# Attention and mixture-of-experts kernel: bias product in fp32r over 96 rows, low part of x on GpSimd, new attention order and start

## The edit

In the expert pass the weighted bias becomes one fp32r product over 96 rows: `wfull` is written three times side by side, transposed to 96 rows, copied with rounding to fp32r by ACT, and DVE replaces the middle 32 rows by what the rounding lost; `b2_part` holds the high part of b2 twice and its low part once. This product moves from the end of a step to the next step, behind the first two products of the first layer. The subtraction that makes `xlo` moves from DVE to GpSimd. Orders on ACT, GpSimd and DVE change around these. In the attention pass PE gathers ahead of the odd transpose, puts both weighted sums of the second pair behind the projection, and does one transpose behind the second scores; DVE does the relations singly at other places and `aggregate` ahead of the maxima. At the start SP loads the ids of two groups ahead of and beside the table's store, ACT's queue takes the attention weights, and DVE does the presence test ahead of the relations. Twelve loads of b2 replace four.

```diff
-        b2_diag = sb("b2_diag", [GB * E, GB * C])
+        b2_diag = sb("b2_diag", [3 * GB * E, GB * C])
+        b2_part = sb("b2_part", [3 * GB * E, GB * C], F32R)
...
-        wfull = ring("wfull", [T, GB, E])
-        wT = ring("wT", [GB * E, T])
+        wfull = ring("wfull", [T, 3, GB, E])
+        wT = ring("wT", [3 * GB * E, T], F32R)
...
@@ SP, the start @@
-            for d in range(2):
-                sp.dma_start(qkv[:, :, d, :], w_qkv.rearrange("(c e) d -> e c d", e=DH)).then_inc(s_ld_att, 16)
...
-            sp.dma_start(b_out_bc[:], b_out.partition_broadcast(128)).then_inc(s_ld_att, 16)
...
+            load_ids(0, 0)
+            sp.wait_ge(s_emb, 1)
+            sp.dma_start(table.rearrange("(c p) n -> p c n", p=128), emb_tab[:]).then_inc(s_table, 16)
+            load_ids(1, 1)
+            sp.wait_ge(s_table, 16)
+            sp.wait_ge(s_start, 1)
+            load_rows(0, 0)
+            load_rows(1, 1)
             looped(sp, step, (2, NG))
@@ GpSimd @@
+            def x_low(g, r):
+                pool.wait_ge(b_xT, g + 1)
+                pool.wait_ge(b_xhi, g + 1)
+                ge(pool, bpe_l1, 4 * (g - 1))
+                pool.tensor_tensor(xlo[r][:], xT[r][:], xhi[r][:].bitcast(F32), ALU.subtract).then_inc(b_xs, 1)
...
-                pool.tensor_tensor(wfull[r][:], hmul[r][:], hot2[r][:], ALU.add).then_inc(b_w, 1)
+                pool.tensor_tensor(wfull[r][:], hmul[r][:].unsqueeze(1).broadcast_to([T, 3, GB, E]),
+                                   hot2[r][:].unsqueeze(1).broadcast_to([T, 3, GB, E]), ALU.add).then_inc(b_w, 1)
...
                     inverse_deviation(k - 1, opp)
+                if live(k + 2):
+                    add_output_bias(k + 2)
                 if live(k):
                     centre(k, par)
+                if live(k - 2):
+                    half_gap(k - 2, par)
+                if live(k):
                     squares(k, par)
                 if live(k - 2):
-                    half_gap(k - 2, par)
                     first_weight(k - 2, par)
                     hot_difference(k - 2, par)
-                if live(k + 2):
-                    add_output_bias(k + 2)
-                if live(k - 2):
                     spread_weight(k - 2, par)
                     all_weights(k - 2, par)
+                if live(k - 1):
+                    x_low(k - 1, opp)
@@ PE, attention step @@
                     dots(2 * a, 0, par, a)
-                if live(a - 1):
-                    turn(4 * a - 1, 1)
                 if live(k):
                     gather(k, par)
                 if live(a - 1):
-                    weigh(2 * a - 1, 2, opp, a - 1)
+                    turn(4 * a - 1, 1)
                 if live(k - 1):
                     turn_normalised(k - 1, opp)
                 if live(k):
                     project(k, par)
                 if live(a - 1):
+                    weigh(2 * a - 1, 2, opp, a - 1)
                     weigh(2 * a - 1, 3, opp, a - 1)
                 if live(a):
                     turn(4 * a, 0)
-                    turn(4 * a + 1, 1)
                 if live(k - 1):
                     keys(k - 1, opp, live(k))
                 if live(a):
                     dots(2 * a + 1, 2, par, a)
-                if live(a):
+                    turn(4 * a + 1, 1)
                     weigh(2 * a, 0, par, a)
@@ PE, expert step @@
-                pe.transpose(Wb[0:GB * E, 256:256 + T], wfull[r][:], ident[:]).then_inc(bpe_wT, 1)
+                pe.transpose(Wb[0:3 * GB * E, 256:256 + T], wfull[r][:], ident[:]).then_inc(bpe_wT, 1)
...
-                pe.wait_ge(b_wT, g + 1)
-                pe.matmul(Wb[:, 0:GB * C], wT[r][:], b2_diag[:], start=True, stop=True).then_inc(bpe_yb, 1)
+                pe.wait_ge(b_wlow, g + 1)
+                pe.matmul(Wb[:, 0:GB * C], wT[r][:], b2_part[:], start=True, stop=True).then_inc(bpe_yb, 1)
...
                     first_layer(k - 2, 1, par)
                 if live(k - 3):
+                    weigh_biases(k - 3, opp)
                     second_layer(k - 3, 0, opp)
...
-                if live(k - 2):
-                    weigh_biases(k - 2, par)
@@ ACT @@
+            for d in range(2):
+                act.dma_start(qkv[:, :, d, :], w_qkv.rearrange("(c e) d -> e c d", e=DH)).then_inc(s_ld_att, 16)
...
-            for b in range(GB):
-                act.dma_start(b2_diag[b * E:b * E + E, b * C:b * C + C], b2).then_inc(s_ld_ffn, 16)
+            for part in range(3):
+                for b in range(GB):
+                    row = (part * GB + b) * E
+                    act.dma_start(b2_diag[row:row + E, b * C:b * C + C], b2).then_inc(s_ld_ffn, 16)
...
                     activate(k - 2, 2, par)
+                    squash_gap(k - 2, par)
                     activate(k - 2, 3, par)
-                    squash_gap(k - 2, par)
...
-                    take_weights(k - 2, par)
                     activate(k - 2, 6, par)
                     activate(k - 2, 7, par)
+                    take_weights(k - 2, par)
@@ DVE @@
-            def x_low(g, r):
...
+            def weights_low(g, r):
+
+                mid = slice(GB * E, 2 * GB * E)
+                dve.wait_ge(b_wT, g + 1)
+                dve.tensor_tensor(wT[r][mid], Wb[mid, 256:256 + T], wT[r][mid].bitcast(F32), ALU.subtract).then_inc(b_wlow, 1)
...
-            relation(0, 0, 0)
-            relation(0, 0, 2)
             dve.wait_ge(s_shifted, 16)
             dve.tensor_scalar(present[:], shifted[:], 0.0, None, ALU.not_equal).then_inc(s_present, 1)
+            relation(0, 0, 0)
+            relation(0, 0, 1)
...
+            relation(0, 0, 2)
+            relation(0, 0, 3)
+            for b in range(GB):
+                relation(1, 1, b)
...
@@ DVE, attention step @@
                     maxima(2 * a, 1)
+                if live(k + 1) and not at(k, 0):
+                    relation(k + 1, opp, 0)
                 if live(k):
                     average(k, par)
                 if live(a - 1):
                     divide(2 * a - 1, 1)
                 if live(k):
-                    dve.wait_ge(s_h, k + 1)
-                if live(k + 1):
-                    relation(k + 1, opp, 0)
+                    statistics_ready(k)
+                if live(k + 1) and not at(k, 0):
+                    relation(k + 1, opp, 1)
                 if live(k):
                     statistics(k, par)
                     statistics_done(k)
+                if live(k + 1) and not at(k, 0):
+                    relation(k + 1, opp, 2)
+                if live(k):
+                    aggregate(k, par)
                 if at(k, 1):
                     split_expert_weights()
                 if live(a):
                     maxima(2 * a + 1, 0)
-                if live(k):
-                    aggregate(k, par)
-                if live(a):
                     maxima(2 * a + 1, 1)
-                if live(k + 1):
-                    relation(k + 1, opp, 2)
+                if live(k + 1) and not at(k, 0):
+                    relation(k + 1, opp, 3)
@@ DVE, expert step @@
                     route_rest(k - 2, par)
+                if live(k - 3):
+                    weights_low(k - 3, opp)
...
                     mix(k - 3, 1, opp)
+                    mix_sum(k - 3, 0, opp)
                 if live(k - 1):
                     route_logits(k - 1, opp)
-                    x_low(k - 1, opp)
                     route_top(k - 1, opp)
...
```

More of the change, by code:

```diff
@@ L230, in build_program @@
         s_heads2 = sem("a_heads2")
-        b_whalf = sem("b_whalf")
+        b_whalf, b_wlow, s_b2_part = sem("b_whalf"), sem("b_wlow"), sem("b2_part")
         s_store = [sem("store_a"), sem("store_b")]
@@ L240, in build_program @@
         HALVES = (0, 64)
-        FFN_LOADED = 16 * (11 + GB)
+        FFN_LOADED = 16 * (11 + 3 * GB)
         L, Y, Dp, Lg, Wb = (S[0], S[1], PT[0], PT[1]), O, M[1], M[0], M[1]
@@ L282, in _, with load_ids @@
             sp.dma_start(emb0[:], emb_ext[T:T + 1, :]).then_inc(s_ld_emb, 16)
-            for d in range(2):
-                sp.dma_start(qkv[:, :, d, :], w_qkv.rearrange("(c e) d -> e c d", e=DH)).then_inc(s_ld_att, 16)
[L285 to L289, removed]
-            sp.dma_start(b_out_bc[:], b_out.partition_broadcast(128)).then_inc(s_ld_att, 16)
[L292 to L297, removed]
+            def load_ids(k, par):
                 ge(sp, s_rel, k - 1)
@@ L301, in step, with load_rows @@
                   .then_inc(s_ids[par], 16)
+            def load_rows(k, par):
                 ge(sp, pe_p1, k - 1)
@@ L306, in step @@
                     sp.dma_start(pe_rows[par][:, b, :], table[bass.ds(first, T), :]).then_inc(s_rows[par], 16)
-            steps(step, 0, 2)
+            def step(k, par):
+                load_ids(k, par)
+                load_rows(k, par)
+            load_ids(0, 0)
[6 more added lines that the diff above has]
+            load_rows(1, 1)
             looped(sp, step, (2, NG))
@@ L548, in logits @@
```

(34 more changed lines are left out.)

## The program it belongs to

```
x: int32 ids (128, 128)                    # B=128 sequences, T=128 tokens, 64 channels
# 1. relation average of position embeddings
rel  = (x[b,i]==x[b,j]) * tril * mask;  norm = column sums of rel (1 where 0)
pe   = emb_table[pos_index(x)];  pe = pe / max(||pe||_over_tokens, 1e-12)
h    = einsum('bji,bjh->bih', rel / norm, pe @ W_in.T) + b_oah
# 2. attention, 4 heads of 64, per sequence
h    = h + softmax(q k^T / 8) v @ w_out.T + b_out      # q, k, v from layernorm(h)
# 3. eight experts, the two best weigh
xn   = layernorm(h) * gamma + beta
w    = softmax(top2(xn @ Wr + br)) spread over the 8 experts (0 elsewhere)
y    = sum_e w[e] * (gelu(xn @ W1[e] + b1[e]) @ W2[e] + b2[e])
out  = h + y
```

## Baseline

| | |
|---|---|
| time, median of 3 runs | 703.59 us (702.13 to 704.79) |
| profiled execution, its own time | 704.46 us |
| its span | 702.7 us |
| granted TensorE clock, mean | 0.985 |
| busy: PE / PEld / DVE / ACT / POOL | 652.0 / 498.9 / 595.0 / 494.6 / 289.7 us |
| share of the span: PE / PEld / DVE / ACT / POOL | 93 / 71 / 85 / 70 / 41 % |
| chain that ended last: PE / issue / DVE / ACT / POOL / DMA / SP queue | 70 / 9 / 9 / 5 / 4 / 1 / 1 % |

### Its profile

One profiled execution on the slowest core, in us unless ns is written; L12 is line 12 of the kernel. 1 busy time (PEld: TensorE's weight loads), 2 busy tenths in 40 slices (PEclk: granted clock), 3 DMA queues, 4 the chain that ended last, 5 costly groups with the idle time before them and its releaser, 6 DMA issues.

```text
span 702.7 us, 28260 instructions
## 1 busy us (share of the span) xinstructions
PE 652.0 (93%) x9473; PEld 498.9 (71%) x9473; DVE 595.0 (85%) x1983; ACT 494.6 (70%) x1187; POOL 289.7 (41%) x571
## 2 busy tenths in 40 slices
PE   1689999999999999999998599999999999999996
PEld 0557777677776777767776477877778778777875
DVE  3477888888888888888875559999999999999997
ACT  0068888878888788887888557776666677666672
POOL 1344534434344343443436534444444444444420
PEclk9999999999999999999999769999999999999999
DMA  5211111111111111111100000000000000000001
GB/s 114 72 43 42 43 37 47 47 37 41 37 47 44 39 42 37 46 42 40 29 3 1 1 2 18 15 15 15 15 14 9 15 15 15 15 15 15 16 18 25
DMA packets 45410, 20.77 MB, mean 30 GB/s; under 512 B 40610, under 2 KB 41250, under 8 KB 45378
## 3 DMA queue, kind: packets, MB, share of 16 engines
q1 hardware_dynamic: 42914, 19.67, 11.0%
q10 hardware_dynamic: 2416, 0.55, 0.4%
q0 software_dynamic: 48, 0.13, 0.1%
HBM read 16.05 MB, written 4.29 MB: 29 GB/s over the span
## 4 chain that ended last, share of the span: by engine, by line
PE 70%; issue 9%; DVE 9%; ACT 5%; POOL 4%; DMA 1%; SPq 1%; DVEq 1%; ACTq 0%; POOLq 0%
PE psO L666 17%; PE psS L655 8%; PE psT L515 8%; PE psS L506 7%; PE psT L655 6%; PE psO L528 5%; PE psM L596 5%; ACT prob L741 4%; DVE xn L1111 3%; PE psM L679 3%; PE psM L540 3%; PE psM L552 2%; DVE nmax L910 2%; PE psM L576 2%; PE psM L585 2%
## 5 line engine op out<-in xcount | busy, mean ns | idle before, releaser
L741 ACT ACTIVATE prob<-psS,nmax 128x128 f32<-128x128 f32 x512 | 139.5, 383 | 20.3 <-DVE nmax L910 20.2
L666 PEld LDWEIGHTS psO<-w_sb,hT 128*64 128x64 f32 x4096 | 126.0, 139 | 16.5 <-issue 11.2
L666 PE MATMUL psO<-w_sb,hT 128*64 128x64 f32 x4096 | 134.8, 225 | 0.8 <-DVE prod L991 0.8
L813 ACT ACTIVATE hT<-psS,b_sb 128x512 f32<-128x512 f32 x128 | 81.0, 687 | 66.2 <-PE psS L655 66.0
L910 DVE TENSOR_REDUCE nmax<-psS 128x4 f32<-128x512 f32 x128 | 86.4, 677 | 19.4 <-PE psS L506 19.4
L528 PE MATMUL psO<-u,probT 128*64 128x65 f32 x2048 | 88.1, 228 | 11.0 <-ACT probT L749 5.5
L528 PEld LDWEIGHTS psO<-u,probT 128*64 128x64 f32 x2048 | 71.6, 138 | 33.9 <-issue 20.1
L1001 DVE TENSOR_REDUCE yout<-prod 128x64 f32<-128x576 f32 x128 | 95.3, 746 | 0.1
L991 DVE TENSOR_TENSOR prod<-psO,wfull 128x512 f32<-128x512 f32 x128 | 87.6, 685 | 3.2 <-PE psO L666 3.2
L749 ACT COPY probT<-psT 128x512 f32<-128x512 f32 x128 | 78.2, 611 | 16.1 <-PE psT L515 15.9
L515 PE MATMUL psT<-ident,prob 128*128 128x128 f32 x512 | 77.2, 283 | 6.2 <-ACT prob L741 3.0
(11 more groups left out here) (141 smaller groups left out, 1222.8 us busy)
## 6 DMA issues: line engine op xcount, KB each, us to landing
ids<-x_ids SPq DMA_DIRECT2D x32, 256.0 KB, 3.1
pe_rows<-table SPq DMA_DIRECT2D x128, 48.0 KB, 1.7
out<-yout SPq DMA_DIRECT2D x32, 128.0 KB, 2.0
qkv<-w_qkv SPq DMA_DIRECT2D x2, 192.0 KB, 3.6
w_f<-w ACTq DMA_DIRECT2D x2, 128.0 KB
w_sb<-w ACTq DMA_DIRECT2D x1, 256.0 KB
table<-emb_tab SPq DMA_DIRECT2D x1, 96.0 KB, 3.9
x_int<-x_ids SPq DMA_DIRECT2D x1, 64.0 KB, 1.9
```

The source lines that it names most:

```text
L666: last = pe.matmul(Y[b % 2][t:t + 64].rearrange("p (c e) -> p e c", e=E)[:, e, :], hT[r][:, e, tok + t:tok + t + 64], w2_sb[:, e, :], star ...
L741: last = act.activation(prob[q][:, 2 * p + r, :], S[r][:, (2 * q + p) * T:(2 * q + p + 1) * T], ACT.Exp, bias=nmax[r][:, q, p:p + 1])
L813: act.activation(hT[r][:, e, :], L[e % 4][:], ACT.Gelu, bias=b1_sb[:, e:e + 1]).then_inc(b_gelu, 1)
```

## A guess before measuring

TensorE and VectorE were taken to bound the expert pass together, both running almost without a gap. 703.6 - 11 (expert pass) - 4 (start) + 3 (attention) = 691.6 us; predicted 691.5, 8 times in 10 between 681 and 700.

## Timing with the edit

New time over old: 1.0209, so slower.

The changed kernel took 718.71 us (717.04 to 720.07, median of 4 runs) against 704.19 us for the kernel before (702.13 to 705.1): ratio 1.0209, 95% interval 1.0177 to 1.0242. It is slower by 2.1%, clear of the noise, where 691.5 us was forecast.

What follows compares the result with a forecast made beforehand.

Steps and rivals of the forecast that it cites:

- the expert pass: -11 us: Expert pass: TensorE and VectorE each lose about 0.4 us a step; with 0.05 for the wider transpose, 0.35 over 32 steps.
- has room for the longer subtraction: Expert pass: GpSimd can take over the subtraction for the low part of x; no time was put on it.
- give up 0.69 us and take back 0.25: Expert pass, VectorE: loses the low part of x, gains a subtraction over 32 partitions; about 0.4 us less a step.
- 0.2 was forecast: Expert pass, TensorE: the fp32r bias product over 96 rows costs about 0.2 us instead of 0.62 for the fp32 one.
- The start (-4 us): Start of the kernel: the load of the ids, 3.93 us on the chain, leaves it.
- The attention (+3 us): Attention pass: between a gain and a loss of 0.3 us a step, a loss of 0.1 taken over 32 steps.
- The way to slower that was named: Late transposes cost 0.4 us in 32 attention steps (+13), new waits keep expert steps' length; about 712 us; slower 0.06.

## Review

### Why the prediction was wrong

**The main cause: VectorE operations with two operands in SBUF stood still while GpSimd worked.** In the changed kernel GpSimd's addition of the output bias (`resid`), its centring (`xc`) and its squares (`sq`) fall onto three small routing operations of VectorE, `hot`, `rest` and the second `rank` of a step. These took 0.48, 0.40 and 0.53 us on average instead of 0.19, 0.18 and 0.20, 0.84 us more in a step; the expert steps went from 9.10 to 9.98 us. With nothing changed but GpSimd's order, set back to the old one, the three were at 0.19 us again, the step at 9.20 us and the kernel at 697.3 us instead of 718.7. The 21 us between them are the cost of the collisions, and they are larger than the whole loss of 14.5 us.

The Trainium skill states the rule on its page SBUF — State Buffer, section Who interferes with whom: a VectorE instruction with two SBUF inputs contends with a GpSimd instruction that reads SBUF, and the one that comes second is blocked until the first is done; a reduction, or an instruction with at most one SBUF input outside the two-port modes, is not. The trace of the changed kernel agrees for these three: each stalled operation starts 0.02 to 0.04 us behind the GpSimd operation and ends 0.05 us behind its end, and a product that reads PSUM ran in 0.69 us, its usual length, beside the GpSimd addition that stalled `hot` in the next step. It does not agree everywhere. In the kernel before, GpSimd's inverse deviation (`rstd`, 1.02 us on 128x4) held nothing: the first `rank` of a step, with two SBUF operands, kept its 0.18 us under it in all 24 steps looked at.

```profile
574.05 1.02 POOL L395 TENSOR_TENSOR rstd<-var,minus_half 128x4 f32<-128x4 f32 x1 [1.36 <-DVE var L1025]
...
574.77 0.18 DVE L947 TENSOR_TENSOR rank<-eq,descend 128x32 f32<-128x32 f32 x1
```

**The step that failed was the expert pass: -11 us, added up from work taken away and given back, with nothing for the new orders on GpSimd and VectorE.** Of GpSimd the prediction said only that it "has room for the longer subtraction". For that subtraction this was right: with GpSimd's old order the low part of x, 1.28 us, ran on GpSimd and no VectorE operation was held by more than some 0.03 us. But room is a matter of how long GpSimd works, and what counted was when: which VectorE operations then stand beside its own. In the kernel before, GpSimd's new order alone cost nothing on balance (703.5 against 703.8 us); there VectorE computed the variance 1.93 us ahead of `hot`, and the addition was over as `hot` came. In the changed kernel the variance stands behind a sum of 0.74 us, and GpSimd's chain behind it arrives with `hot`. That it takes both moves is read from the timelines, not tested. With the old GpSimd order and the variance moved early again, the variance itself, a single-source operation, stood still for 0.67 us beside the low part of x on GpSimd, and the kernel took 710.2 us. Whether it ran in a two-port mode no view shows.

**The -11 us was also mis-sized: without any collision the term is between nothing and 3 us worse.** The prediction let VectorE give up 0.69 us and take back 0.25. By the starts of the instructions, removing the low part of x gave 0.60 (573.11 to 573.71), the subtraction over 32 partitions cost 0.31 (532.47 to 532.78), and four other starts came later: 0.11 behind `rest`, 0.12 behind `gap`, 0.10 behind the logits, where the low part of x used to fill the time until they could be read, and 0.08 in the order of variance and rank. Sum: -0.60 + 0.31 + 0.41 = +0.12, and the collision-free step was 9.20 us against 9.10, which is 3 us over 32 steps; the kernel took 697.3 us against 696.6 with the old expert pass and the new start and attention. TensorE did get shorter, its new bias product being 0.32 us from start to start (582.47 to 582.79) against 0.62 (0.2 was forecast), but VectorE has no gap to let it use that. With the old order and without the subtraction for the weights' low part the step was 8.83 us and the kernel 686.4 us; that kernel leaves the low part out.

Two of those late starts fit a rule of the Trainium skill's page VectorE: DVE Perf Modes, section Two Vector instructions with no wait between them: an instruction whose operands begin in another group of 32 partitions than those of the last one in the same memory starts only when all earlier ones are finished. The trace agrees: the subtraction works on partitions 32 to 63, it starts at the end of `rest` (0.18 us, next start 0.21 later), and the next operation behind it that reads PSUM starts at the end of `gap` (0.16, next start 0.19); with the old order and without the subtraction the next starts come 0.11 and 0.07 us behind those of `rest` and `gap`. No run moved the subtraction to other partitions, so that it is the partitions is not shown.

**The start (-4 us) had the right sign and was too small.** The load of the ids was to leave the chain. With the attention and the start alone changed, the kernel took 696.6 against 703.5 us: 6.9 us, of which 6.1 show at the first scaling of gathered rows (17.94 us, 17.75 in the changed kernel, against 24.00). The table's store also starts earlier: before, it stood on the chain behind the issue of the attention's loads, at 6.69 us; with the attention and the start alone changed it starts at 5.95, and in the changed kernel the chain runs past it.

**The attention (+3 us) was in effect nothing.** The forecast was that late transposes would cost 0.1 us a step. The mechanism was there: the second exponentials stand behind the copy of the transposed matrix, which waits 0.37 us for the transpose, and no longer wait for the maxima. But the keys start 0.21 us earlier (2.71 us behind the first exponentials instead of 2.92), which gave all of it back, and the step is 11.01 us against 11.02.

**The way to slower that was named**, late transposes and new waits in the expert steps for 712 us, was wrong in both halves, and that 712 lies close to the measured 718.7 is chance. The late transposes cost nothing. TensorE did wait, 1.3 us a step, for the weights' low part; that wait was mostly VectorE's stalls seen from TensorE, and fell to 0.37 us when only GpSimd's order was changed. What the subtraction still costs then is read from VectorE's starts: without it they came 0.56 us a step sooner, 0.19 of which went into a later start of the logits, partly a wait for TensorE, and the step fell by 0.37, from 9.20 to 8.83 us.

It is chance too that 697.3 us, the kernel without collisions, lies in the range of 681 to 700: the start and the attention together gave 6.9 us where 1 was forecast, and the expert pass none of its 11.

### What to carry to other kernels

Before work is moved to GpSimd, or its order is changed, lay its operations beside VectorE's in time, and look for VectorE operations with two SBUF operands, or single-source ones such as the variance here, under them: a busy share says nothing about that. A stall of this kind is in no view of waits; it shows as an operation that is longer than elsewhere, often in some steps only, and that ends with an operation on the other engine. Where two engines are both full, a saving counts by the start-to-start times of the fuller list after the change, small late starts included.

### What the runs showed of the hardware

- A small VectorE operation of 0.19 us became 0.62 to 0.77 us beside a GpSimd operation of 0.61 to 0.74 us on 128x256, and a single-source one of 0.16 us became 0.83 us beside a GpSimd subtraction of 1.28 us on 128x512; all ended 0.02 to 0.05 us behind it. TensorE's records show this only as waits further on.
- Not every GpSimd operation held VectorE: under the inverse deviation, 1.02 us on 128x4, `rank` kept its 0.18 us and `nmean` its 0.16.
- Who is held turns on hundredths of a microsecond. `hot` was held when the addition started 0.02 us ahead of it (541.10 and 541.12) and not when it started 0.05 behind it (531.08 and 531.02). In six of the 24 steps `rank` kept its 0.19 us beside the squares, and the squares took 0.67 to 0.68 us instead of 0.61.
- The stalls settled into a pattern: steps with `hot` stalled alternate with steps with `rest` stalled. Those with `rank` stalled besides take 10.1 us, those without 9.65, and the one step in which only GpSimd's squares were the longer took 9.17.
- The same GpSimd order cost about 21 us in one kernel and nothing on balance in another.
